# Scan kernel on one core: C repeated over the partitions by a transfer, and input and output stages with several sequences in flight

**Trace summary.** One profiled execution on the slowest core, in us unless ns is written; L12 is line 12 of the kernel. 1 busy time (PEld: TensorE's weight loads), 2 busy tenths in 40 slices (PEclk: granted clock), 3 DMA queues, 4 the chain that ended last, 5 costly groups with the idle time before them and its releaser, 6 DMA issues. The chain is left out here.

```text
span 5920.3 us, 137436 instructions
## 1 busy us (share of the span) xinstructions
PE 5030.9 (85%) x44320; PEld 3349.6 (57%) x44320; DVE 4286.4 (72%) x8929; ACT 3878.1 (66%) x12978; POOL 3164.2 (53%) x3668
## 2 busy tenths in 40 slices
PE   7997799999999999999999999999999655777765
PEld 5776455555555555555555555555555314666654
DVE  4443788777888777878877888778887336888864
ACT  6663566666666666666666666666666347999960
POOL 0000666656665666566666666566656105898860
PEclk8887899999999999999999999999999767777776
DMA  0000211121112211122111211122111110000002
GB/s 16 14 14 32 65 46 48 48 62 49 48 48 54 57 46 48 46 61 55 48 48 46 64 48 48 47 57 55 48 46 46 39 53 8 0 0 0 0 12 89
DMA packets 215676, 245.78 MB, mean 42 GB/s; under 512 B 18281, under 2 KB 195570, under 8 KB 214002
## 3 DMA queue, kind: packets, MB, share of 16 engines
q1 hardware_dynamic: 215026, 237.48, 14.5%
HBM read 38.22 MB, written 16.78 MB: 9 GB/s over the span
## 5 line engine op out<-in xcount | busy, mean ns | idle before, releaser
L829 POOL TENSOR_TENSOR rot<-mm 128x512 f32<-128x512 f32 x768 | 1081.6, 1418 | 699.5 <-DVE mm L601 699.5
L705 ACT ACTIVATE Pm<-bS,nm 128x96 f32<-128x96 f32 x3072 | 994.9, 340 | 2.4 <-DVE nm L567 1.8
L823 POOL TENSOR_TENSOR rot<-rot,ir 128x1024 f32<-128x1024 f32 x384 | 791.2, 2082 | 19.0 <-POOL ir L147 7.4
L754 ACT ACTIVATE qT<-bM 128x512 f32<-128x512 f32 x384 | 229.3, 597 | 711.0 <-PE bM L464 711.0
L417 PEld LDWEIGHTS bO<-PT,Vb 96*64 96x64 f32 x12288 | 420.4, 137 | 481.9 <-ACT PT L719 344.5
L705 ACT ACTIVATION_READ_ACCUMULATOR Pm<-bS,nm 128x1 f32 x3072 | 635.1, 207 | 0.0
L1117 ACT ACTIVATE n_dA<-ssm_dt,n_A 128x64 f32 (+1 forms) x2048 | 613.6, 374 | 0.2 <-DVE n_A L1223 0.2
L417 PE MATMUL bO<-PT,Vb 96*64 96x64 f32 x12288 | 526.5, 228 | 86.5 <-ACT PT L719 83.3
L738 ACT ACTIVATE sq<-bA 128x512 f32<-128x512 f32 x384 | 228.7, 595 | 559.2 <-PE bA L429 559.2
L464 PE MATMUL bM<-idn,rot 128*128 128x128 f32 x3072 | 491.4, 283 | 115.8 <-ACT qT L754 48.3
L1076 PE MATMUL n_bS<-ssm_bc,n_idn 128*128 (+1 forms) x2112 | 368.4, 348 | 228.8 <-ACT n_Bs L1129 204.1
(11 more groups left out here) (244 smaller groups left out, 11082.5 us busy)
## 6 DMA issues: line engine op xcount, KB each, us to landing
Vb<-Vn SPq DMA_DIRECT2D x192, 384.0 KB, 4.1
Vb<-Vn SPq DMA_DIRECT2D x192, 256.0 KB, 3.9
Vb<-Vn SPq DMA_DIRECT2D x192, 96.0 KB, 3.9
Wqk<-f_wqk SPq DMA_DIRECT2D x6, 1024.0 KB, 5.7
xq<-xT SPq DMA_DIRECT2D x48, 128.0 KB, 2.6
xw<-xT SPq DMA_DIRECT2D x48, 128.0 KB, 3.2
xf<-xT SPq DMA_DIRECT2D x48, 128.0 KB, 2.3
xq<-xT SPq DMA_DIRECT2D x48, 127.8 KB, 2.7
```

Of the source, the lines that this page charges most:

```text
L705: w = f(Pm[:, n % 2, i], bS[:, half * 512 + k * KB:half * 512 + (k + 1) * KB], ACT.Exp, bias=nm[:, n % 2, i:i + 1], scale=1.0, accum_out=s ...
L823: tt(a, a, inv.unsqueeze(3).broadcast_to([P, T4, HG, DH]), ALU.mult).then_inc(s_kn, 1)
L829: tt(rot[:, par, j], mm[:, j % 2, 0], mm[:, j % 2, 1], ALU.add).then_inc(s_rope, 1)
```

**Timings so far.**

- median of three runs: 5923.22 us
- the profiled execution: its own time, its span: 5922.3 us, 5920.3 us
- granted TensorE clock, mean over the span: 0.925 of full speed
- main hardware DMA queue: 215026 packets, 237.48 MB, 14.5% of 16 engines' span
- 4760 to 4870 us (inputs), busy us of 110: PE 58.41, DVE 44.54, ACT 45.66, POOL 0.00; clock 0.64
- 5100 to 5700 us (scan), busy us of 600: PE 445.68, DVE 506.39, ACT 570.40, POOL 534.85; clock 0.80
- 5780 to 5920 us (output), busy us of 140: PE 71.37, DVE 58.92, ACT 7.35, POOL 0.00; clock 0.66
- last scan step on VectorE, last sum on ScalarE: end at 5720.2 and 5747.1 us

**Computes.**

```python
xi, z = split(x @ W_in.T, 2)                      # 256 channels each
xi = silu(depthwise_conv4(xi) + conv_b)
xd = xi @ W_x.T                                   # 1 + 16 + 16 columns
dt_in, Bp, Cp = xd[..., :1], xd[..., 1:17], xd[..., 17:]
dt = clip(softplus(dt_in @ W_dt.T + b_dt), 1e-4, 10.0)
A = -exp(minimum(A_log, 5.0))
def step(h, ins):                                 # 512 times, h: 8 x 256 x 16
    dt_t, B_t, C_t, x_t = ins
    dA = exp(clip(dt_t[:, :, None] * A, -20.0, 0.0))
    dBu = clip(dt_t[:, :, None] * B_t[:, None, :] * x_t[:, :, None], -10.0, 10.0)
    h = clip(h * dA + dBu, -100.0, 100.0)
    return h, einsum('bds,bs->bd', h, C_t)
out = ((layernorm(y) * ln_w + ln_b + D_param * xi) * silu(z)) @ W_out.T
x = x + out + local_attention_stack(xn)
```

**Modification.** It has three parts. In the scan, C is stored to DRAM once and read back chunk by chunk, repeated over the 128 partitions by the transfer, into two buffers in turn; TensorE's and ScalarE's share in it is gone. In the input stage the loop over sequences is unrolled, most tiles have two or eight copies, one ReLU of two moves to ScalarE, and Exp and Ln run for groups of five and three sequences. In the output stage most tiles are doubled, the affine step of the layer norm moves from VectorE to ScalarE, and the work of sequence b+1 is issued among that of sequence b. `past(eng, s, n)` is a wait for n events of semaphore s, none if n is 0 or less; `loaded` is `past` on the loads of a sequence; `rsqrt_psum` is a helper the kernel had: 13 operations on 128x4, against the 11 of `rsqrt` and one addition ahead of it.

```diff
-        xcv = sb("m_xcv", [P, NH, L])
-        xis = sb("m_xis", [P, NH, L])
-        szs = sb("m_szs", [P, NH, L])
+        xcv = sb("m_xcv", [P, 2, NH, L])
+        xis = sb("m_xis", [P, B, NH, L])
+        szs = sb("m_szs", [P, 2, NH, L])
-        ab = sb("m_ab", [P, NH, L])
-        re = sb("m_re", [P, NH, L])
-        bank = [ctx.enter_context(nc.psum_tensor(f"m_b{i}", [P, 512], F32)) for i in range(8)]
+        ab = sb("m_ab", [P, B, NH, L])
+        bX, bZ, bD = ([ctx.enter_context(nc.psum_tensor(f"m_{n}{i}", [P, 512], F32)) for i in range(NH)] for n in "xzd")
+        bR, bQ = (ctx.enter_context(nc.psum_tensor(f"m_{n}", [P, 512], F32)) for n in "rq")
+        GROUPED = ((0, 5), (5, B))
+        CV = 4
...
-            with pe.Fori(0, B) as b:
-                pe.wait_ge(s_x, 1 + (b + 1) * 16)
-                pe.wait_ge(s_cv, 1 + b * 2 * 4)
-                pe.wait_ge(s_sl, 1 + b * 4)
-                for m in range(4):
-                    w = mul(bank[m][:], win[:, m * P:(m + 1) * P], xn[:, 0], start=True, stop=True)
-                w.then_inc(s_in, 1)
-                pe.wait_ge(s_sl, 1 + b * 4 + 2)
-                pe.wait_ge(s_row, 1 + b * 2)
-                for o, c in ((bank[4][0:32, :], slice(0, 32)), (bank[5][0:1, :], slice(32, 33))):
+
+            def project_x(b):
+                past(pe, s_x[b % 2], 16 * (b // 2 + 1))
+                for h in range(NH):
+                    past(pe, s_cv, CV * NH * (b - 1) + CV * (h + 1))
+                    mul(bX[h][:], win[:, h * P:(h + 1) * P], xn[:, b % 2], start=True, stop=True).then_inc(s_inx, 1)
+
+            def project_z(b):
+                past(pe, s_sz, NH * b)
+                for h in range(NH):
+                    w = mul(bZ[h][:], win[:, DIN + h * P:DIN + (h + 1) * P], xn[:, b % 2], start=True, stop=True)
+                w.then_inc(s_inz, 1)
+
+            def widths_and_mixes(b):
+                past(pe, s_sx, NH * (b + 1))
+                past(pe, s_row, 2 * b)
+                for o, c in ((bR[0:1, :], slice(32, 33)), (bQ[0:32, :], slice(0, 32))):
                     for h in range(NH):
-                        w = mul(o, wx[:, h, c], xis[:, h], start=h == 0, stop=h == NH - 1)
-                w.then_inc(s_xd, 1)
-                pe.wait_ge(s_row, 1 + b * 2 + 2)
-                pe.wait_ge(s_re, 1 + b * 2)
+                        w = mul(o, wx[:, h, c], xis[:, b, h], start=h == 0, stop=h == NH - 1)
+                    w.then_inc(s_xd, 1)
+
+            def widths(b):
+                past(pe, s_row, 2 * b + 1)
                 for h in range(NH):
-                    w = mul(bank[6 + h][:], wdt[:, h * P:(h + 1) * P], dtr[:], start=True, stop=True)
-                w.then_inc(s_dtp, 1)
+                    past(pe, (s_re0, s_re1)[h], b)
+                    w = mul(bD[h][:], wdt[:, h * P:(h + 1) * P], dtr[:], start=True, stop=True).then_inc(s_dtp, 1)
+
+            project_x(0)
+            project_z(0)
+            for b in range(B):
+                if b + 1 < B:
+                    project_x(b + 1)
+                widths_and_mixes(b)
+                if b + 1 < B:
+                    project_z(b + 1)
+                widths(b)
 
...
+            act.wait_ge(s_zero, 1 + 1)
+
+            def gated_x(b):
                 for h in range(NH):
-                    f(xis[:, h], xcv[:, h], ACT.Silu).then_inc(s_sl, 1)
-                act.wait_ge(s_in, 1 + b + 1)
+                    past(act, s_cv, CV * NH * b + CV * (h + 1))
+                    f(xis[:, b, h], xcv[:, b % 2, h], ACT.Silu).then_inc(s_sx, 1)
+
+            def gated_z(b):
+                past(act, s_inz, b + 1)
+                past(act, s_stz[b % 2], 16 * (b // 2))
                 for h in range(NH):
-                    f(szs[:, h], bank[2 + h][:], ACT.Silu).then_inc(s_sl, 1)
-                act.wait_ge(s_xd, 1 + b + 1)
-                f(bc[0:32, :, bass.ds(b, 1)].rearrange("p t a -> p (t a)"), bank[4][0:32, :], ACT.Copy).then_inc(s_row, 1)
-                f(dtr[:], bank[5][0:1, :], ACT.Copy).then_inc(s_row, 1)
-                act.wait_ge(s_dtp, 1 + b + 1)
-                act.wait_ge(s_sum, 1 + b * 2)
-                for h in range(NH):
-                    f(ab[:, h], ab[:, h], ACT.Exp, scale=-1.0).then_inc(s_ex, 1)
-                act.wait_ge(s_ex, 1 + (b + 1) * 2)
-                for h in range(NH):
-                    f(ab[:, h], ab[:, h], ACT.Ln, bias=1.0).then_inc(s_ln, 1)
+                    f(szs[:, b % 2, h], bZ[h][:], ACT.Silu).then_inc(s_sz, 1)
+
+            def rows(b):
+                past(act, s_xd, 2 * b + 1)
+                past(act, s_dtp, NH * b)
+                f(dtr[:], bR[0:1, :], ACT.Copy).then_inc(s_row, 1)
+                past(act, s_xd, 2 * b + 2)
+                f(bc[0:32, :, b], bQ[0:32, :], ACT.Copy).then_inc(s_row, 1)
+
+
+            def sizes(b):
+                past(act, s_dtp, NH * b + 1)
+                f(ab[:, b, 0], bD[0][:], ACT.Abs, bias=vc[:, 0, BDT:BDT + 1]).then_inc(s_abs, 1)
+                f(width(b, 0), bD[0][:], ACT.Relu, bias=vc[:, 0, BDT:BDT + 1]).then_inc(s_re0, 1)
+                past(act, s_dtp, NH * b + 2)
+                f(ab[:, b, 1], bD[1][:], ACT.Abs, bias=vc[:, 1, BDT:BDT + 1]).then_inc(s_abs, 1)
+
+            for first, end in GROUPED:
+                for b in range(first, end):
+                    gated_x(b)
+                    if b > first:
+                        sizes(b - 1)
+                    gated_z(b)
+                    rows(b)
+                sizes(end - 1)
+                for b in range(first, end):
+                    past(act, s_abs, NH * (b + 1))
+                    f(ab[:, b], ab[:, b], ACT.Exp, scale=-1.0).then_inc(s_ex, 1)
+                for b in range(first, end):
+                    past(act, s_ex, b + 1)
+                    f(ab[:, b], ab[:, b], ACT.Ln, bias=1.0).then_inc(s_ln, 1)
 
...
-            with dve.Fori(0, B) as b:
-                dve.wait_ge(s_in, 1 + b + 1)
-                dve.wait_ge(s_sl, 1 + b * 4)
-
+
+            def convolve(b):
                 for h in range(NH):
-                    ts(xcv[:, h], bank[h][:], vc[:, h, CW + 3:CW + 4], vc[:, h, CB:CB + 1], ALU.mult, ALU.add)\
-                        .then_inc(s_cv, 1)
-                for k in range(1, 4):
-                    for h in range(NH):
-                        dve.wait_ge(s_cv, 1 + b * 8 + 2 * k - 1 + h)
-                        stt(xcv[:, h, k:L], bank[h][:, 0:L - k], vc[:, h, CW + 3 - k:CW + 4 - k], xcv[:, h, k:L],
-                            ALU.mult, ALU.add).then_inc(s_cv, 1)
-                dve.wait_ge(s_abs, 1 + (b + 1) * 2)
+                    o, base = xcv[:, b % 2, h], CV * NH * b + CV * h
+                    past(dve, s_inx, NH * b + h + 1)
+                    past(dve, s_sx, NH * (b - 2) + h + 1)
+                    ts(o, bX[h][:], vc[:, h, CW + 3:CW + 4], vc[:, h, CB:CB + 1], ALU.mult, ALU.add).then_inc(s_cv, 1)
+                    for k in range(1, 4):
+                        past(dve, s_cv, base + k)
+                        stt(o[:, k:L], bX[h][:, 0:L - k], vc[:, h, CW + 3 - k:CW + 4 - k], o[:, k:L], ALU.mult, ALU.add)\
+                            .then_inc(s_cv, 1)
+
+            def positive(b):
+                past(dve, s_abs, NH * (b + 1))
+                ts(width(b, 1), bD[1][:], vc[:, 1, BDT:BDT + 1], 0.0, ALU.add, ALU.max).then_inc(s_re1, 1)
+
+            def step_widths(b):
+                past(dve, s_ln, b + 1)
                 for h in range(NH):
-                    ts(re[:, h], bank[6 + h][:], vc[:, h, BDT:BDT + 1], 0.0, ALU.add, ALU.max).then_inc(s_re, 1)
+                    past(dve, (s_re0, s_re1)[h], b + 1)
+                    tt(width(b, h), width(b, h), ab[:, b, h], ALU.add).then_inc(s_sum, 1)
                 for h in range(NH):
-                    dve.wait_ge(s_ln, 1 + b * 2 + h + 1)
-                    dve.wait_ge(s_re, 1 + b * 2 + h + 1)
-                    tt(re[:, h], re[:, h], ab[:, h], ALU.add).then_inc(s_sum, 1)
+                    past(dve, s_sum, NH * b + h + 1)
+                    ts(width(b, h), width(b, h), 1e-4, 10.0, ALU.max, ALU.min).then_inc(s_dt, 1)
                 for h in range(NH):
-                    dve.wait_ge(s_sum, 1 + b * 2 + h + 1)
-                    ts(dt[:, bass.ds(b + h * B, 1)].rearrange("p a t -> p (a t)"), re[:, h], 1e-4, 10.0, ALU.max, ALU.min).then_inc(s_dt, 1)
-                for h in range(NH):
-                    dve.wait_ge(s_dt, 1 + b * 2 + h + 1)
-                    tt(u[:, :, bass.ds(b + h * B, 1)].rearrange("p t a -> p (t a)"), dt[:, bass.ds(b + h * B, 1)].rearrange("p a t -> p (a t)"),
-                       xis[:, h], ALU.mult).then_inc(s_u, 1)
-
-
-def build_ssm_scan(nc, alog, ident_d, dt, u, bc):
+                    past(dve, s_dt, NH * b + h + 1)
+                    past(dve, s_sx, NH * (b + 1))
+                    tt(inputs(b, h), width(b, h), xis[:, b, h], ALU.mult).then_inc(s_u, 1)
+
+            split, ready = GROUPED[0][1], 0
+            for b in range(B):
```

(269 more changed lines are left out.)

65 lines of the change are left out of this document (21 added, 44 removed).

**Outcome.** Faster: a run takes 3.3% less time than it did.

The changed kernel takes 5729.27 us (median of four runs, 5720.61 to 5733.88) against 5923.27: 194 us less, a ratio of 0.9667 with a 95% interval of 0.9653 to 0.9681.

| kernel | inputs | scan | output | median |
|---|---|---|---|---|
| before | 240.6 | 821.2 | 173.2 | 5923 |
| after | 144.9 | 769.7 | 128.9 | 5729 |
| change | -95.7 | -51.5 | -44.3 | -194 |

What follows compares the result with a forecast made beforehand. Three stages in series at the program's end bound the time, so their savings add: 51 (scan) + 77 (inputs) + 56 (output) = 184 us, taken as 178, giving 5745 us, between 5710 and 5785.

Steps and rivals of the forecast that it cites:

- because some waits will survive: Whole sum: the stage savings of 184 us were taken as 178 to allow for remaining waits.
- Inputs, 77 forecast: Input stage: overlapping sequences turns 8 x 27 = 216 us into 139, 77 us less.
- Overlapped I expect 13: Input stage: an overlapped sequence takes 13 us instead of 27.0.
- Pause and drain: Input stage: one pause for grouped Exp and Ln and an end drain of about 20 us, together 35 us.
- Scan, 51 forecast: Scan: without C's copies on ScalarE a chunk takes 22.6 us instead of 24.2, 51 us less over 32 chunks.
- The next limit: Scan: without the copies VectorE still needs 22.4 us a chunk, GpSimd 21.8 and ScalarE about 21.
- C's transfer of a chunk: Scan: 2,048 pieces of 512 bytes at 64 ns a packet take 8 us on 16 engines, hidden behind a chunk.
- the rival: Scan: C's transfer holds each chunk to 30 us, scan 186 us longer, time 5976 us; slower had chance 0.03.
- Output, 56 forecast: Output stage: 8 x 20.4 us becomes 20 + 7 x 12.5, 56 us less.
- scale, centre, gate, project and spread, about 12.5 us: Output stage: the remaining loop for each sequence after the first, 12.5 us in place of 20.4.
- The head: Start of the output stage: the first sequence stays at full length, counted as 20 us.

**Why the prediction was right, and where its terms missed.**

The forecast was 5745 us (5710 to 5785), the time 5729.27. Three stages follow one another at the end of the program, and what each loses comes off the total: the spans show 95.7 (inputs), 51.5 (scan) and 44.3 us (output) less, the forecast had 77, 51 and 56. Its sum of 184 is near the measured 191.5 partly by luck: 19 us too few in the inputs and 12 too many in the output are errors of opposite sign. The 6 us that it took off "because some waits will survive" rest on no row.

**The main cause is the input stage with several sequences in flight.** With that stage alone in the kernel before, the time fell by 96 us. With its new tiles kept but one sequence issued after the other, 70 of the 96 us came back; with the grouping of Exp and Ln undone instead, none did. The 70 us are overlap and the higher clock together. Extra products that raised the clock of the old serial stage from 0.67 to 0.78 gave 5 us; in the one turn where all products on the chain ran at the higher clock a sequence took 23.3 us instead of 27.0, so the clock by itself could give about 24 us by estimate. The remaining 25 us are the shorter chain of one sequence: 23.9 us when issued one after the other.

**Inputs, 77 forecast, 96 measured: the step that missed was "Overlapped I expect 13" us a sequence.** It took TensorE's work between 8.5 us (higher clock) and 15 (lower) and settled in between. Once a next sequence was always ready, TensorE did not stop: from 4707.6 to 4744.7 us it was busy 37.10 of 37.10 us, the granted clock was 1.00, and each of the four sequences took 9.3 us. So TensorE is the limit there, and the clock follows from the overlap. The Trainium skill, "TensorE: Matmul & The Clock Gate", section "Loop structure matters more than you think", says that whether matmuls stay warm is set by the loop nest, back to back against a wait between; by that rule the full clock follows, and the trace agrees.

Pause and drain missed the other way. From the first convolution operation on, the forecast was 8 x 13 and 35 us for both, 139 us. The trace has 129.1 us: 8 x 8.9, a pause of 23.5 and a drain of 34.2. The rest of the miss is in the kernel before: from the same point its stage took 222.7 us, not 8 x 27 = 216, and the stretch ahead of that point shrank by 2.1 us with the change.

**Table loads.** In the changed kernel ScalarE ran its first group of Exp and Ln from 4743.97 to 4757.57 us, and the turn around it took 32.4 us instead of 9.3. With Exp and Ln run for each sequence by itself, 18 more loads, the stage took 141.9 us instead of 144.9: the later turns grew to 12.9 to 18.1 us, but the long turn was gone and the drain 5.8 us shorter. The Trainium skill, "ScalarE: Activation LUTs", section "What ACT_TABLE_LOAD costs", puts a switch at about 2.66 us, 1.28 of it the load. The load agrees with the trace (1.28 us). Of the rest nothing is seen here: the load starts 0.01 us after the operation ahead of it ends, and the Exp behind it 0.02 us after the load. The section "Rules for kernel authors" of the same page of the Trainium skill asks to group by table set; here the grouping gained nothing on balance.

**Scan, 51 forecast, 51.5 measured: right, for the reason given.** ScalarE set the chunk and C's copies cost it work and waiting. The runs divide the 1.58 us a chunk: the four copies put back without a partner returned 0.41, TensorE's products and ScalarE's waiting for them, with the copy cut to one column, returned 1.07. ScalarE's own times agree: before, it worked 23.1 us of a chunk of 24.28 and waited 1.2. The next limit was named rightly too: VectorE's three operations take 1.39 us a step from start to start, 1.47 in one step of four, which is 22.5 of the 22.7 us.

**C's transfer of a chunk, "8 us" in the forecast, took 18.7** (median from issue to landing). The 64 ns a packet held (18084 packets in 35.4% of 16 engines' 200 us are 62.6 ns), but dividing by 16 assumed that all engines work on it all the time; 8 of 18.7 us means that they were busy 43% of it. It cost nothing: a buffer is free when GpSimd's product with it ends, 9 us after its start, and needed again two chunks after that start, so there are about 2 x 22.7 - 9 = 36 us. So the rival, a scan held by the transfer at 30 us a chunk, stayed away by a factor of two.

**Output, 56 forecast, 44 measured: the step that missed was the loop "scale, centre, gate, project and spread, about 12.5 us".** It left out that TensorE runs in program order. The variance of sequence b+1 and the mean of b+2 stand ahead of the projection of b, 3.57 and 3.46 us at the lower clock, though the gated tile was ready 5.2 us before the projection started; a sequence took 13.4 us. With the mean moved into TensorE's wait for the squares (the input of the variance) it took 11.1 us and the stage 20.8 us less, with the clock at 0.78 instead of 0.72. The loop accounts for 7 x 0.9 = 6 us of the miss. The head, from the last sum to the first residual, accounts for 5.1: it was taken to stay as it was and grew from 26.7 to 31.8 us for the same reason, and with the mean moved it was 27.0. The stage's other changes, its doubled tiles and the affine step on ScalarE, have no run of their own.

**What to carry to other kernels.**

When a serial stage is overlapped, sum each engine's work in program order: an operation that is off one sequence's chain can still stand in front of the next one's critical operation. The clock of TensorE is a result of that schedule and belongs into the estimate. Being the busiest engine is not enough for the full clock: it was 1.00 in the input stage, where TensorE was busy 47.78 of 49 us, and 0.72 in the output stage, where it was the busiest too but 68.31 of 93 us. Where an engine is nearly full, count its waits on a partner beside its work: here waiting for TensorE returned 1.07 us a chunk, 2.3 us of copies only 0.41, as the engine had 1.5 us of slack for them. Work that is batched to save switches makes the others wait for the batch: here that took back what it gave.
